# A graph network's first steps gather raw node features and transform them on the chip while the node table is made

## The chip, the cores and the metric

One core of a Trainium2 chip runs the whole program in one launch. The metric is the device time of one execution in microseconds (us). The profile is one further execution, recorded by the hardware profiler, with its own time. Engines are named as follows: TensorE (PE) multiplies matrices, VectorE (DVE) and ScalarE (ACT) work elementwise, GpSimd (POOL) issues gathers here, SyncE (SP) issues plain transfers. ScalarE can issue transfers too, on a queue of its own.

## The reference

Two layers of message passing over 6250 nodes with 128 features and 106250 edges. The first layer, which the change touches, is in essence:

```python
xs = s @ W_up0 / 32 ** 0.5                            # node features: scalar part
xv = einsum('nmc,mk->nkc', v, W_up1) / 32 ** 0.5      # and vector part
h = silu(emb(edge_length) @ mlp_w0 + mlp_b0)          # weights of each edge by a small MLP
h = silu(h @ mlp_w1 + mlp_b1)
w = (h @ mlp_w2 + mlp_b2).reshape(-1, 4, 32)
Y1 = 3 ** 0.5 * edge_vec / norm(edge_vec)
ss, vv = xs[senders], xv[senders]                     # gather of transformed rows
m0, m1 = w[:, 0] * ss, w[:, 1] * ss * Y1
m2, m3 = w[:, 2] * vv, w[:, 3] * dot(vv, Y1) / 3 ** 0.5
out = segment_sum([m0, m3, m1, m2], receivers) @ W_out / 64 ** 0.5 / 16
x = layernorm(x + out)
```

The transform by `W_up0` and `W_up1` is linear and acts on each node's row by itself, so it can be done before the gather (once for each node) or after it (once for each edge). The second layer gathers from tables made of the new `x` and is untouched.

## The kernel before

The edges are sorted by receiver and cut into 832 tiles of 128, eight tiles to a step, 104 steps. Four slots hold gathered rows (`gx`) and their indices (`idx`), so step j uses slot j mod 4. The first layer has two blocks, `prepare` and `edges0`; at the end of a block all five engines wait for each other.

`prepare` does these things side by side, each engine in the order in which its code stands, as a wait on any engine holds up all that is written behind it there:

- **The node table.** Transposed features (`x_t`, seven groups of 896 nodes) are loaded; TensorE multiplies them by `w_up` (`node_rows`, line 600), ScalarE copies the result with its factor into `tab` (line 432), SyncE stores it as `node0` in memory (line 390). The seven areas for `x_t` are borrowed: one from the edge vectors' place, two from the sums, four from the gather slots.
- **The embedding of the lengths.** VectorE splits the lengths into three bf16 parts (lines 525 to 531), SyncE stores them, between the stores of the table, and loads them back in another layout (`narrow`, line 407). TensorE spreads them over rows (`widen`, line 609), ScalarE squares each product (`square`, line 439) and takes one exponential over the first six squares and one over the last seven (`power`, line 444).
- **The first MLP steps.** From the first exponential on, TensorE and ScalarE take turns: `first` (line 622), SiLU, `layer0_second` (line 194), SiLU, `layer0_third` (lines 703 and 705), and so again for the next step (SiLU at line 189).
- **Norms of the edge vectors.** SyncE loads the vectors once all stores of the table have landed (lines 410 and 411). VectorE, which first converts receivers and starts (lines 554 to 563, loaded behind `narrow` by SyncE), squares and sums them (lines 569 and 571); ScalarE takes the root (line 471), VectorE the reciprocal and the products (lines 580 to 583), then the keys of the rows (lines 585 to 590).
- **The first gathers.** GpSimd makes constants, the last of them the identity (line 504), waits for all seven stores of the table (line 506) and then issues the gathers of steps 0 to 2 from `node0` (line 655), one for each tile.

SiLU, Exp and Sqrt each need another table of ScalarE's; a switch shows as a table load. Before the change the order is Exp, SiLU, Sqrt, SiLU, Exp.

`edges0` is a loop of 26 passes over four steps each: VectorE waits for a step's gathers (`landed`), multiplies the rows with the MLP's output and the vectors (lines 723 to 739), ScalarE scales the components (line 747), TensorE sums by receiver with a one-hot matrix (line 1020) and goes on with the MLP of later steps. SyncE reloads the indices of a slot once its gathers have landed (line 806), the first ones by `early_idx` at the block's start.

## Time and profile before

| | us |
|---|---|
| median of 3 runs | 2836.31 (2825.33 to 2840.16) |
| the profiled execution | 2829.68 |
| its span, first to last instruction | 2827.8 |
| end of the block `prepare` in it | 56.7 |
| mean granted TensorE clock | 0.807 of 2.4 GHz |

Busy shares over the span are 71% for TensorE, 52% for VectorE, 47% for ScalarE and 57% for GpSimd; they are means over stages with different limits. A row of the timeline gives start, duration, engine, line, operation, output and inputs, the count of merged instructions and, in brackets, the idle time just before with what ended it. "issue" there is time in which nothing that the profile shows was waited for, and "remote" a release that it can't place.

### The profile page before, as it was taken

How to read it: one execution, taken by the hardware profiler on the slowest of the kernel's cores; microseconds unless marked ns; L12 is line 12 of the kernel's file. 1: busy time of each engine (PE TensorE's matmuls, PEld its weight loads, DVE VectorE, ACT ScalarE, POOL GpSimd, SP SyncE). 2: the span in 40 equal slices, each digit the busy share in tenths (PEclk: the TensorE clock that was granted, in tenths of full speed). 3: DMA queues.
4: the chain of work that ended last, by engine and by line, in shares of the span. 5: the costliest groups of instructions: out<-in, count | busy, mean ns of one | idle time of the engine just before them, and what ended most of it. 6: DMA issues, size and time to landing. Idle time of an engine off the chain costs nothing. (4 is left out here: it accounts for less than half of the span.)

```text
span 2827.8 us, 43589 instructions
## 1 busy us (share of the span) xinstructions
PE 2001.7 (71%) x9979; PEld 1565.3 (55%) x9979; DVE 1473.6 (52%) x3716; ACT 1326.0 (47%) x4373; POOL 1605.2 (57%) x1691
## 2 busy tenths in 40 slices
PE   6678878788787878788756656655656566665666
PEld 3455656566555656556545545555555555555555
DVE  6454444344344444344335337665566666665657
ACT  5456555466565556565514324333343434333344
POOL 6545656556555556555544555566556656656653
PEclk6788988889888889898878787777777777777778
DMA  8211222222222222222235543343343334333432
GB/s 261 71 32 50 58 60 63 55 61 64 55 63 61 57 60 64 55 61 62 66 114 160 135 123 91 90 97 88 84 96 94 90 92 95 91 92 90 96 82 62
DMA packets 220621, 236.11 MB, mean 83 GB/s; under 512 B 72861, under 2 KB 162889, under 8 KB 220140
## 3 DMA queue, kind: packets, MB, share of 16 engines
q0 software_dynamic: 53184, 109.45, 16.6%
q1 hardware_dynamic: 79419, 70.25, 8.1%
q10 hardware_dynamic: 87968, 55.87, 7.8%
q8 instruction: 16, 0.26, 0.0%
q14 instruction: 34, 0.27, 0.0%
HBM read 190.83 MB, written 44.57 MB: 83 GB/s over the span
## 5 line engine op out<-in xcount | busy, mean ns | idle before, releaser
L655 POOL DMA_INDIRECT gx<-node_d,idx x831 | 805.0, 969 | 595.6 <-issue 251.5
L655 POOL DMA_INDIRECT gp<-p_tab_d,idx x831 | 788.5, 949 | 590.1 <-issue 240.2
L1020 PEld LDWEIGHTS ps_a<-hot,msg 128*128 128x128 f32 x3324 | 465.1, 218 | 362.3 <-issue 341.6
L1020 PE MATMUL ps_a<-hot,msg 128*128 128x128 f32 x3324 | 507.2, 308 | 197.8 <-issue 109.2
L747 ACT ACTIVATE msg<-ws,y 128x32 f32<-128x32 f32 x2448 | 542.0, 311 | 13.6 <-issue 10.1
L2050 PE MATMUL ps_e<-win,hot_x 128*128 128x129 f32 x1664 | 330.3, 370 | 293.8 <-issue 175.9
L2050 PEld LDWEIGHTS ps_e<-win,hot_x 128*128 128x128 f32 x1664 | 303.3, 276 | 318.0 <-issue 202.3
L723 DVE TENSOR_TENSOR ws<-ps_w,gx 128x256 f32<-128x256 f32 (+1 forms) x105 | 44.3, 422 | 542.1 <-remote 450.8
L189 ACT ACTIVATE h<-ps_h,b 128x512 f32<-128x512 f32 x208 | 141.6, 681 | 320.3 <-remote 188.1
L1935 ACT ACTIVATE hid<-hid,score 128x128 f32<-128x128 f32 x832 | 277.5, 393 | 10.1
L2187 DVE TENSOR_TENSOR hot_x<-key_row,ps_s 128x1024 f32<-128x1024 bf16 x104 | 126.4, 1216 | 296.9 <-remote 261.8
L2139 PE MATMUL ps_g<-hot,hid 128*128 128x128 f32 x1664 | 234.7, 294 | 51.8 <-issue 49.5
L2139 PEld LDWEIGHTS ps_g<-hot,hid 128*128 128x128 f32 x1664 | 227.1, 209 | 66.6 <-issue 57.3
L705 PE MATMUL ps_w<-w,h 128*128 128x256 f32 x832 | 245.3, 444 | 5.7 <-issue 5.4
L705 PEld LDWEIGHTS ps_w<-w,h 128*128 128x128 f32 x832 | 171.8, 217 | 85.0 <-issue 61.3
L2232 DVE TENSOR_TENSOR hid<-ps_e,gp 128x387 f32<-128x387 f32 (+1 forms) x312 | 143.1, 509 | 81.2 <-remote 60.0
L1931 ACT ACTIVATE score<-hid 128x3 f32<-128x3 f32 (+1 forms) x312 | 60.6, 194 | 251.4 <-issue 146.1
L1169 DVE TENSOR_TENSOR acc<-acc,ps_a 128x256 f32 x105 | 44.3, 422 | 201.2 <-remote 129.9
L2145 PE MATMUL ps_s<-hot_n,sc 128*128 128x128 f32 x416 | 78.6, 314 | 97.0 <-issue 76.1
L1016 PE MATMUL ps_h<-emb,w 16*128 16x512 f32 x202 | 128.2, 717 | 22.7 <-ACT h L189 22.6
L2209 DVE TENSOR_TENSOR acc<-acc,ps_g 128x128 f32 x416 | 119.4, 287 | 31.0 <-issue 17.6
L2195 DVE TENSOR_TENSOR hot<-ps_s,key 128x1024 f32<-128x1024 f32 x104 | 126.5, 1216 | 6.0 <-issue 5.8
(292 smaller groups left out, 2417.9 us busy)
## 6 DMA issues: line engine op xcount, KB each, us to landing
win<-q_tab_d ACTq DMA_DIRECT2D x408, 64.5 KB
key_row<-key_row_d ACTq DMA_DIRECT2D x100, 256.0 KB
gx<-node_d,idx POOLq DMA_INDIRECT x831
gp<-p_tab_d,idx POOLq DMA_INDIRECT x831
p_tab_d<-acc SPq DMA_DIRECT2D x23, 516.0 KB
q_tab_d<-unit_area SPq DMA_DIRECT2D x36, 258.0 KB
q_tab_d<-acc SPq DMA_DIRECT2D x5, 774.0 KB
emb<-emb_d SPq DMA_DIRECT2D x102, 32.0 KB
```

Source lines behind the costliest of these rows:

```text
L189: e.activation(mlp[f"h{layer}"][:], mlp["ps_h"][:], ACT.Silu, bias=w[f"b{layer - 1}"][:]).then_inc(ok, 1)
L655: e.indirect_dma_start(out=buf[:, h, t, :], out_offset=None, in_=table, in_offset=bass.IndirectOffsetOnAxis(ap=idx[:, h, t:t + 1], axis=0) ...
L705: last = e.matmul(ps_w[:, 2 * t:2 * t + 2, :], h2[:, t * P:(t + 1) * P], w["w2"][:], start=False, stop=t % 2 == 1)
L747: last = e.activation(self.cols[1][:, tile, c, :], self.ws[:, tile, :], ACT.Copy, scale=y[:, c:c + 1])
L1016: e.matmul(ps_h[:], w["w0"][:], emb[:, h, :], start=True, stop=True).then_inc(h1_mm, 1)
L1020: last = e.matmul(ps_a[:, h, b, :], msgs[h].tile(t, b), hot[:, h, t, :], start=t == tiles.start, stop=t == tiles.stop - 1)
L1935: last = e.activation(hid[:, h, t, 0:H], hid[:, h, t, 0:H], ACT.Relu, scale=score[:, h, t:t + 1])
L2050: last = e.matmul(ps_e[:, q, at:at + PW], hot_x[:, h, t, :], win[:, h, t // 2, :], start=True, stop=True)
L2139: e.matmul(ps_g[:, h, t // 2, :], hid[:, h, t, 0:H], hot[:, h, t, :], start=t % 2 == 0, stop=t % 2 == 1)
L2187: e.tensor_tensor(hot_x[:, h].rearrange("p t n -> p (t n)"), key_row[:, h, :], part.to_broadcast([P, TPS * P]), ALU.is_equal).then_inc(hx_ ...
L2195: e.tensor_tensor(hot[:, h], spread(iota[:, 0:P], 1, TPS), spread(k["key"][:, tiles], 2, P), ALU.is_equal).then_inc(hot_ok, 1)
L2232: e.tensor_tensor(hid[:, h, mine, :], ps_e[:, q, 0:n * PW].rearrange("p (t n) -> p t n", t=n), gp[:, u, mine, :], ALU.add).then_inc(pre_ok, 1)
```

## The change

Steps 0 and 1 (`RAW = 2`) no longer gather from the table. Their sixteen tiles are gathered from the input `x` itself, as soon as indices and identity are there, in four chunks of four tiles. Each chunk is then turned on TensorE (`turn`, four transposes), copied out by ScalarE (`turn_out`), multiplied by `w_up` (`raw_rows`) and copied back into its gather slot with the factor (`raw_out`). Chunks 0 and 1 stand ahead of the widening products, chunk 2 around the first MLP product and chunk 3 around the second SiLU pair. Step 2 still gathers from the table. To make room, two of the `x_t` areas move from the gather slots to the place of the embedding.

Besides, the parts of the lengths and `narrow` are stored and loaded by ScalarE's queue, between its copies of the table; receivers and starts are loaded by that queue at the very start; the vectors' load is issued behind the last store of the table without waiting until it has landed; the Sqrt stands ahead of the first SiLU (so the tables go Exp, Sqrt, SiLU, Exp); the indices of steps 4 and 5 are loaded in `prepare` rather than in `edges0`. Semaphore counts of slots 0 and 1 start four tiles lower (`whole_step`).

```diff
-        x_t += [w["gx"][:, u].rearrange("p t f -> p (t f)")[:, 0:XT] for u in range(SLOTS)]
+        x_t += [emb[:, n * XT:(n + 1) * XT] for n in range(2)]
+        x_t += [w["gx"][:, u].rearrange("p t f -> p (t f)")[:, 0:XT] for u in range(RAW, SLOTS)]
+        turned = acc[:, at + cols + 6 * TILES:at + cols + 6 * TILES + 4 * P]
...
+        raw_landed = [sem for u in range(RAW) for sem in (raw_in[u], w["landed"][u])]
+        raw_tiles = [w["gx"][:, c // 2, 4 * (c % 2):4 * (c % 2) + 4, :] for c in range(2 * RAW)]
+        ps_turn, ps_raw = (ps_m[:, 1, 4 * b:4 * b + 4, :] for b in range(2))
...
             @block.sync
                 load_rows_t(e, 0, 0, SPLIT)
                 load_rows_t(e, by_sync[0])
+                for u in range(RAW):
+                    load_idx(u)
                 e.dma_start(length, a["length"].rearrange("e (q n) -> (e q) n", q=WIDE)).then_inc(ld_len, 16)
...
+                for g in range(NG):
                     e.wait_ge(tab_ok, g + 1)
                     e.dma_start(node0_g[:, g * GRP:(g + 1) * GRP, :], tab[g]).then_inc(tab_st, 16)
-                store_rows(0)
-                store_rows(1)
-                store_part(0)
...
-                e.wait_ge(len_st, 16 * 3)
-                e.dma_start(narrow, dram["length"]).then_inc(ld_len, 16)
-                e.dma_start(dst_i[:], a["dst"]).then_inc(ld_dst, 16)
-                e.dma_start(start_i, a["start"][:, 0:LTILES // 2].to_broadcast([P, LTILES // 2])).then_inc(ld_dst, 16)
-                e.wait_ge(tab_st, 16 * NG)
                 e.dma_start(vec, a["vec"]).then_inc(ld_vec, 16)
...
                 store_powers(e, dram, k, emb_st, 0)
+                for u in range(RAW):
+                    for sem in (raw_in[u], w["landed"][u]):
+                        e.wait_ge(sem, 16 * 4)
+                    e.dma_start(w["idx"][:, u, :], a["src"].bitcast(u32)[:, (SLOTS + u) * TPS:(SLOTS + u + 1) * TPS])\
+                        .then_inc(w["idx_in"][u], 16)
...
             @block.scalar
+                e.dma_start(dst_i[:], a["dst"]).then_inc(ld_dst, 16)
+                e.dma_start(start_i, a["start"][:, 0:LTILES // 2].to_broadcast([P, LTILES // 2])).then_inc(ld_dst, 16)
...
+                def turn_out(c):
+                    e.wait_ge(raw_mm, 2 * c + 1)
+                    e.activation(turned, ps_turn.rearrange("p t f -> p (t f)"), ACT.Copy).then_inc(raw_ok, 1)
+
+                def raw_out(c):
+                    e.wait_ge(raw_mm, 2 * c + 2)
+                    e.activation(raw_tiles[c], ps_raw, ACT.Copy, scale=float(MUL) ** -0.5).then_inc(raw_ok, 1)
...
-                for g in range(NG):
+                for g in range(3):
                     node_rows(g)
+                store_part(0)
+                node_rows(3)
+                store_part(1)
+                node_rows(4)
+                store_part(2)
+                for g in range(5, NG):
+                    node_rows(g)
+                e.wait_ge(len_st, 16 * 3)
+                e.dma_start(narrow, dram["length"]).then_inc(ld_len, 16)
+                for c in range(2):
+                    turn_out(c)
+                    raw_out(c)
                 for s in range(early):
                     square(s)
                 power(0)
+                turn_out(2)
                 square(early)
                 square(early + 1)
+                raw_out(2)
+                e.wait_ge(norm_ok, 1)
+                e.activation(norm2[:], norm2[:], ACT.Sqrt, scale=1.0 / 3.0).then_inc(root_ok, 1)
                 e.preload_act_table(ACT.Silu)
                 layer0_silu(e, w, mlp, 1, 1)
...
                 square(early + 4)
-                e.wait_ge(norm_ok, 1)
-                e.activation(norm2[:], norm2[:], ACT.Sqrt, scale=1.0 / 3.0).then_inc(root_ok, 1)
-                e.preload_act_table(ACT.Silu)
                 layer0_silu(e, w, mlp, 1, 2)
                 square(early + 5)
+                turn_out(3)
                 layer0_silu(e, w, mlp, 2, 2)
+                raw_out(3)
                 square(early + 6)
                 power(1)
...
             @block.gpsimd
+                for u in range(RAW):
+                    e.wait_ge(w["idx_in"][u], 16)
+                    e.sem_inc(gate, 1)
+                    for c in range(2):
+                        gather_step(e, w["idx"], a["x"], w["gx"], dict([(u, raw_landed[2 * u + c])]), u, range(4 * c, 4 * c + 4))
                 e.wait_ge(tab_st, 16 * NG)
                 e.sem_inc(gate, 1)
-                for u in range(SLOTS - 1):
+                for u in range(RAW, SLOTS - 1):
...
             @block.tensor
+                def turn(c):
+                    e.wait_ge(raw_landed[c], 16 * 4)
+                    if c == 0:
+                        e.wait_ge(g_own, 8)
+                        e.wait_ge(tab_ok, NG - 1)
+                    for t in range(4):
+                        last = e.transpose(ps_turn[:, t, :], raw_tiles[c][:, t, :], k["ident"][:])
+                    last.then_inc(raw_mm, 1)
+
+                def raw_rows(c):
+                    e.wait_ge(raw_ok, 2 * c + 1)
+                    for t in range(4):
+                        last = e.matmul(ps_raw[:, t, :], turned[:, t * P:(t + 1) * P], w_up[:], start=True, stop=True)
+                    last.then_inc(raw_mm, 1)
+
+                for c in range(2):
+                    turn(c)
+                    raw_rows(c)
                 for s in range(early + 2):
                     widen(s)
...
+                turn(2)
                 e.wait_ge(mlp_ok, 1)
                 e.wait_ge(tab_ok, NG)
                 e.wait_ge(exp_ok, 1)
                 first(0)
+                raw_rows(2)
                 widen(early + 2)
...
                 widen(early + 5)
+                turn(3)
                 layer0_second(e, w, mlp, 2)
+                raw_rows(3)
                 widen(early + 6)
...
+def whole_step(u):
+    return 16 * (TPS - 4 if u < RAW else TPS)
...
-                for u in range(SLOTS - 2):
-                    early_idx(u)
                 store_powers(e, dram, k, mlp["emb_st"], 1)
```

## Rows read from the trace of the kernel before

**Rows 1.** The page: its head, and two of the costliest groups (busy, mean ns, idle before).

```profile
span 2827.8 us, 43589 instructions
...
L747 ACT ACTIVATE msg<-ws,y 128x32 f32<-128x32 f32 x2448 | 542.0, 311 | 13.6 <-issue 10.1
...
L723 DVE TENSOR_TENSOR ws<-ps_w,gx 128x256 f32<-128x256 f32 (+1 forms) x105 | 44.3, 422 | 542.1 <-remote 450.8
```

**Rows 2.** The preparation block's own line: durations in ns, first and last start in us.

```profile
L370 DVEq EVENT_SEMAPHORE  x2: 21/21/21, 55.6 to 56.7; - x2
L370 ACTq EVENT_SEMAPHORE  x2: 17/17/17, 56.3 to 56.7; - x2
L370 SPq EVENT_SEMAPHORE  x2: 17/262/508, 56.5 to 56.7; - x2
L370 POOLq EVENT_SEMAPHORE  x2: 17/17/17, 56.5 to 56.6; - x2
```

**Rows 3.** Timeline, ScalarE and TensorE in the preparation.

```profile
27.70 0.61 PE L609 MATMUL ps_h<-acc,of_row 48*128 48x512 bf16 x1 [10.91 <-DMA acc<-length_d]
...
32.02 2.76 ACT L444 ACTIVATE acc<-acc 128x3072 f32<-128x3072 f32 x1
...
34.93 2.04 PE L622 MATMUL ps_h<-acc,w 16*128 16x512 f32 x2 [2.28 <-ACT acc L444]
...
37.25 0.69 ACT L189 ACTIVATE h<-ps_h,b 128x512 f32<-128x512 f32 x1
...
41.38 1.28 ACT L471 ACT_TABLE_LOAD   x1
...
41.80 3.78 PE L705 MATMUL ps_w<-w,h 128*128 128x256 f32 x8
...
42.68 0.90 ACT L471 ACTIVATE norm<-norm 128x832 f32<-128x832 f32 x1
...
47.63 0.69 ACT L189 ACTIVATE h<-ps_h,b 128x512 f32<-128x512 f32 x1 [2.75 <-PE ps_h L622]
...
53.06 3.19 ACT L444 ACTIVATE acc<-acc 128x3584 f32<-128x3584 f32 x1
```

**Rows 4.** Timeline, GpSimd: last constant, first and sixteenth gather.

```profile
10.62 0.90 POOL L504 TENSOR_SCALAR_AFFINE_SELECT ident<-ident 128x128 f32<-128x128 f32 x1 [0.17 <-POOL ident L503]
...
24.37 1.16 POOL L655 DMA_INDIRECT gx<-node_d,idx  x1 [12.86 <-issue]
...
45.96 0.95 POOL L655 DMA_INDIRECT gx<-node_d,idx  x1 [0.30 <-issue]
```

**Rows 5.** Timeline, VectorE: receivers' conversion and the norms' sum.

```profile
29.24 0.60 DVE L554 CAST dstf<-dst_i 128x848 f32<-128x848 int32 x1 [7.46 <-DMA startf<-in_start]
...
36.74 2.75 DVE L571 TENSOR_REDUCE norm<-acc 128x832 f32<-128x2496 f32 x1
```

**Rows 6.** Timeline, SyncE's queue: the vectors' load and the next that waits for it.

```profile
23.38 0.33 SPq L411 DMA_DIRECT2D acc<-in_vec  x1
...
32.99 0.33 SPq L415 DMA_DIRECT2D acc<-in_dst_row  x1
```

**Rows 7.** Transfers: count, KB each, median us from issue to landing.

```profile
gx<-in_x_t SPq DMA_DIRECT2D x3, 448.0 KB, 8.4
...
length_d<-acc SPq DMA_DIRECT2D x3, 208.0 KB, 5.2
...
x_d<-acc SPq DMA_DIRECT2D x1, 64.0 KB, 2.3
```

**Rows 8.** Windows: us, busy PE, PEld, DVE, ACT, POOL, clock, DMA share, GB/s.

```profile
20.00:25.00 5.00, 0.00 (x0) 0.00 (x0) 1.71 (x3) 0.00 (x0) 0.63 (x1) 0.50 1.18 325
...
35.00:40.00 5.00, 4.94 (x7) 1.03 (x7) 4.96 (x5) 4.06 (x6) 4.09 (x4) 0.50 1.04 317
```

**Rows 9.** Timeline of the edge loop's first pass.

```profile
65.03 0.32 ACT L747 ACTIVATE msg<-ws,y 128x32 f32<-128x32 f32 x1 [0.73 <-issue]
...
85.22 3.78 PE L1020 MATMUL ps_a<-hot,msg 128*128 128x128 f32 x16
```

32 lines of the change are left out of this document (15 added, 17 removed).

## The prediction

> **What bounds the kernel now.** I read the page first [rows 1]: the span is 2827.8 us, and in the first layer's edge loop VectorE waits long for TensorE (450.8 us "remote" in front of one product alone), not for GpSimd's gathers. The change leaves that loop's work alone and touches the preparation ahead of it. So the question is when the loop may start, and I went to the line of the preparation's block, whose rows are the engines' arrivals at its end [rows 2]: VectorE 55.6, ScalarE 56.3, GpSimd and SyncE 56.5; all leave at 56.7. It is a near tie. The timeline of the stretch then shows why each is late.
>
> GpSimd waits for the stored table: it is free at 10.62 + 0.90 = 11.52, its first gather starts at 24.37, the sixteenth at 45.96, so 21.59 / 15 = 1.44 us each [rows 4]. Step 0 to 2 are 24 gathers, which fill the time to the block's end.
>
> ScalarE and TensorE hand work to each other [rows 3]: the lengths land at 27.70 (first widening product), six squares, one exponential (32.02 to 34.78), first-layer product (34.93, 2.04), SiLU at 37.25, second product, SiLU, third product, SiLU at 47.63 (which waited 2.75 for TensorE), and a last exponential from 53.06 to 56.25. From the first SiLU to the end are 19.0 us.
>
> The DMA engines are full: their share is 1.18 at 20 to 25 us and 1.04 at 35 to 40, and the granted clock is 0.50 (1.2 GHz) in both windows [rows 8].
>
> **The change part by part.** Sums stand against the profiled execution (2829.68 us, span 2827.8).
>
> *Gathers (GpSimd).* Sixteen now need only the indices and start at about 12.0; 24 end at 12.0 + 24 x 1.44 = 46.6, ten us before the old end. This alone gains nothing, as ScalarE arrives 0.2 us earlier than GpSimd did. After the block, step 3's gathers start at the block's end as before.
>
> *Raw tiles in front of the lengths (TensorE).* Two chunks of four tiles are turned and transformed in program order before the first widening product, which therefore waits for the eighth gather. That starts at 12.0 + 7 x 1.44 = 22.1. The trace of before has no landing time for a gather of 64 KB (128 rows of 128 floats). The bounds are a 64 KB store in a quiet stretch, 2.3 us, and a 448 KB load in the crowded start, 8.4 us; nearest is the 208 KB store in the same crowd, 5.2 [rows 7], and for a third of its bytes I take 4.0: landed at 26.1 (24.4 to 30.5). Then four transposes, a ScalarE copy, four products. At 0.50 clock a 128-column f32 pass takes 3.78 / 16 = 0.236 us [rows 9], a product is two passes (16 rows for 8 tiles), a transpose one: 0.95 + 0.69 (a 128x512 pass from PSUM, as the SiLU's [rows 3]) + 1.89 = 3.5. The first widening comes at 29.6 instead of 27.70: **+1.9** (+0.2 to +6.3). Its lengths are no later than that: their load now goes out some 1 us earlier by ScalarE's queue, and whatever that gains waits behind the raw tiles.
>
> *Between the exponential and the first SiLU (ScalarE).* Before: 34.78 to 37.25, 2.5 us, of which the first product's 2.04 hides a table load. Now the third chunk's products stand behind the first product, and the chunk's second copy, the Sqrt and its two loads stand ahead of the SiLU: 0.15 + 2.04 + 1.89 + 0.69 = 4.77, Sqrt with its load 1.28 + 0.90, SiLU's load 1.28: 8.2 us. **+5.8** (+3.9 if the products ran at full clock). Its cover was the wait in front of the SiLU at 47.63: there the Sqrt and its second load stood from 41.38 [rows 3], while TensorE did the third product. The load that falls away lay in the same gap, so it gains nothing.
>
> That the Sqrt waits for the norms here costs no more: VectorE's 7.5 us wait for the receivers [rows 5] goes, the vectors' load is issued at about 19 instead of 23.38 (its landing took up to 9.6 us: the next issue on that queue waits for it at 32.99 [rows 6]), so the norms (5.75 us of squares and sum, ending at 39.49 [rows 5]) are ready at 35 to 38; ScalarE asks at 34.78 + 1.9 + 4.8 = 41.5. VectorE gets its root at 43.7, as it did before (43.6), and arrives at 55.7 again.
>
> *Behind the first SiLU.* The fourth chunk's transposes stand between a widening product and the second-layer product: about 0.7 us not covered by the SiLU beside it. Its products run behind that second-layer product (1.89) and the copy behind them, while the last square used to follow after 0.6: 1.89 + 0.69 - 0.6 = 2.0. **+2.7** (+1.2 at full clock).
>
> *Queues.* ScalarE issues two more loads ahead of its first pass, three stores that wait for VectorE's parts with the table's copies 3 to 6 behind them, and `narrow`, at 0.33 us each [rows 6]; the table's copies end about 1 us later, hidden by the wait for the raw tiles, and 1 us more if that wait goes. SyncE's queue loses these issues; its two index loads move from behind the block to ahead of its end, where it waits anyway. Receivers and starts (636 KB) now go out at the very start and push table inputs back by about 2 us at the 325 GB/s of [rows 8]; TensorE's products there run at ScalarE's pace and take it up.
>
> Sum: 1.9 + 5.8 + 2.7 = **10.4 us later**: ScalarE ends at 66.6, the loop starts at 67.1. Nothing behind it is shortened. 2829.68 + 10.4 = 2840. That execution is 6.6 below the median of the three runs; over all four executions (2825.33, 2829.68, 2836.31, 2840.16) the mean is 2832.9, and on that I put it: **2843 us**, +0.3%. A measurement here tells about 0.5% (14.2 us) from no change, so my forecast is no change that can be measured, on the slow side.
>
> The Trainium skill (Trainium Kernel Development and Optimization, Key Constraints) says that DMAs of the Sync, Scalar and GpSimd queues run on the same 16 engines, and that issuing from several saves only issue time. It speaks against the move of the lengths; in before all of them went by one queue, so no row shows whether it holds here, and the result that it gives stands below.
>
> **Rivals.**
>
> *Queue rule: the lengths land later.* If a second queue brings nothing while the engines are full [rows 8], the eight raw gathers (0.5 MB) and the receivers (0.64 MB) go ahead of the lengths: 1.15 MB at 325 GB/s is 3.5 us, less the 1 us earlier issue, so 30.2 instead of 27.70, and with two index loads issued ahead of the lengths' first load (0.33 us each, as the issues of [rows 6]) 30.9. Then the first part is +3.2 instead of +1.9: +11.7, 2845. For it: shares above 1.0. Against: a queue of its own lets the lengths pass the table's stores, behind which a part took 5.2 us to land [rows 7]. This would be the result by the page named above.
>
> *Slower: the raw tiles land late.* The eighth gather holds up TensorE, and with it everything on ScalarE, one for one. Its place is the wait ahead of the second chunk's transposes; it decides from a landing 7.8 us after its start (first widening at 33.4; sum 14.2). At the upper bound of 8.4 the sum is 14.8, and each 0.3 us on a gather's pace adds 2.1: 2848 to 2852. For it: the full DMA engines, and loads in that crowd at 8.4 [rows 7]. Against: a gather is small, and GpSimd's own queue need not stand behind the table's stores.
>
> *The clock stays up.* If the raw products keep TensorE at 2.4 GHz, the chain behind the first SiLU loses half of three products of 2.04 and one of 3.78 us [rows 3], -5.0, and the three parts of the sum lose 1.4, 2.0 and 1.5: +0.5, 2833. Against: at 35 to 40 us TensorE was busy for 4.94 of 5 us and the granted clock stayed at 0.50 [rows 8].
>
> *The loop's code lies elsewhere.* ScalarE, TensorE, SyncE and GpSimd have more or fewer instructions ahead of the edge loop. In the first pass ScalarE issued single activations with pauses of 0.73 us in between [rows 9]; in the whole run its component copies lose 10.1 us to issue [rows 1]. One pause more or less in each of the 26 passes is 19 us: 2862 or 2824, either way. The Trainium skill (Runtime: NRT & Kernel Launch, Instruction fetch mechanics) says a taken branch out of the fetched window stalls for a fetch; the trace names no fetch. Against: these pauses are mostly hidden in waits for TensorE.
>
> **How the numbers follow.** Forecast (5 to 14 us later) 54%, clock up 10%, queue rule 8% (half beyond 14.2), late tiles 12% (beyond), code moved 14% (half each way), mere scatter 2%. Slower: 4 + 12 + 7 + 1 = 24%; faster: 7 + 1 = 8%; same 68%. Range: the lower bounds at full clock (about +1) on the fastest execution give 2826, the upper (+14.8) on the slowest 2855; the moved code widens it to 2823 to 2860.
>
> **What would show it.** Right: GpSimd's first gather near 12; first widening product at 28 to 31, waited for by a gather; first SiLU at 43 to 47 with two table loads ahead of it; last exponential ending at 63 to 69; ScalarE last at the block's end. Wrong: a block's end at or before 57, a clock of 1.00 between 20 and 60 us, SiLU waiting for the norms, or a loop whose length from block to block differs by over 8 us.

## The result: faster by 1.3%, against the forecast

The changed kernel takes 2797.15 us (median, 2780.55 to 2812.99) where the kernel before takes 2838.28 (2823.64 to 2843.63) on the same chip: ratio **0.9865, 95% interval 0.9835 to 0.9895**. The forecast of 2843 us, no change on the slow side, was wrong, and the time lies far outside its range of 2823 to 2860. On another chip the same comparison gave 0.9965 (0.9925 to 1.0005; e5 below).

The profiled execution took 2799.57 us with a span of 2797.8, against 2829.68 and 2827.8. Its page, in the columns of [rows 1]:

```profile
span 2797.8 us, 43740 instructions
...
L1078 PE MATMUL ps_a<-hot,msg 128*128 128x128 f32 x3324 | 510.7, 312 | 150.8 <-remote 71.2
L778 DVE TENSOR_TENSOR ws<-ps_w,gx 128x256 f32<-128x256 f32 (+1 forms) x105 | 44.2, 421 | 606.1 <-remote 492.9
L802 ACT ACTIVATE msg<-ws,y 128x32 f32<-128x32 f32 x2448 | 541.0, 311 | 9.2 <-issue 5.7
```

One more group of its trace:

```profile
L1227 DVE TENSOR_TENSOR acc<-acc,ps_a 128x256 f32 x105 | 44.3, 422 | 90.8 <-issue 40.2 <-PE ps_a L1078 32.0 <-remote 18.4
```

The page of the kernel before:

```profile
L1020 PE MATMUL ps_a<-hot,msg 128*128 128x128 f32 x3324 | 507.2, 308 | 197.8 <-issue 109.2
...
L1169 DVE TENSOR_TENSOR acc<-acc,ps_a 128x256 f32 x105 | 44.3, 422 | 201.2 <-remote 129.9
```

Busy times are as before (L802 541.0 against 542.0 in [rows 1]). TensorE's sums of messages (L1078, before L1020) wait less, 150.8 us against 197.8. VectorE's wait ahead of `ws` grew, from 542.1 [rows 1] to 606.1 us, but its wait for these sums (L1169, now L1227) fell from 201.2 to 90.8, so that the two together are 46.4 us shorter.

Where the time went is read from the blocks' ends. The changed kernel's preparation ends here (columns of [rows 2]):

```profile
L378 ACTq EVENT_SEMAPHORE  x2: 17/17/17, 67.8 to 68.1; - x2
L378 SPq EVENT_SEMAPHORE  x2: 17/17/17, 68.0 to 68.1; - x2
```

and its first layer's loop ends here:

```profile
L861 SPq EVENT_SEMAPHORE  x2: 17/17/17, 1404.9 to 1405.0; - x2
```

against the same block in the kernel before:

```profile
L801 SPq EVENT_SEMAPHORE  x2: 17/17/17, 1442.9 to 1443.1; - x2
```

| us | before | after | difference |
|---|---|---|---|
| preparation, to the block's end | 56.7 | 68.1 | **+11.4** |
| first layer's loop | 1386.4 | 1336.9 | **-49.5** |
| second layer | 1384.7 | 1392.7 | +8.0 |

The preparation did what the forecast said (+10.4). The loop, of which the forecast said that nothing is shortened, lost 49.5 us with the same work in it. The second layer's +8.0 lies within the scatter: over the eight profiles on chips of this speed (the two kernels, e9 to e14) it took 1380.0 to 1405.3 us, 1380.0 to 1393.7 in kernels with before's order of the preparation and 1381.9 to 1405.3 with after's.

**Inside the loop.** One product on VectorE, `ws`, marks each step. Up to step 16 the loop takes 9.7 us less (219.2 to 209.5), from step 16 to 101 it takes 38.2 less (1126.6 to 1088.4), behind that 1.5 less. The first of these is no more than scatter: in the eight profiles that stretch takes 208.2 to 224.0 us in before's order and 209.5 to 219.5 in after's. The usual step (the median) is 12.55 us in both kernels. But in the kernel before, one step in twelve comes early and the next late; the timeline of VectorE there (start, duration in us):

```profile
527.18 0.42 DVE L723 TENSOR_TENSOR ws<-ps_w,gx 128x256 f32<-128x256 f32 x1 [6.58 <-remote]
...
539.82 0.42 DVE L723 TENSOR_TENSOR ws<-ps_w,gx 128x256 f32<-128x256 f32 x1 [5.91 <-remote]
...
546.54 0.42 DVE L723 TENSOR_TENSOR ws<-ps_w,gx 128x256 f32<-128x256 f32 x1 [0.70 <-PE ps_w L705]
...
570.04 0.42 DVE L723 TENSOR_TENSOR ws<-ps_w,gx 128x256 f32<-128x256 f32 x1 [0.42 <-PE ps_w L705]
...
584.20 0.42 DVE L723 TENSOR_TENSOR ws<-ps_w,gx 128x256 f32<-128x256 f32 x1 [6.33 <-remote]
```

Steps of 12.6, 6.7, 23.5 and 14.2 us. The pair in the middle takes 30.2, two usual steps 25.1: some 5 us lost, 7 with the step behind it. There are seven such pairs (steps 25, 37, ... 97). The changed kernel has none; the same stretch there:

```profile
544.57 0.42 DVE L778 TENSOR_TENSOR ws<-ps_w,gx 128x256 f32<-128x256 f32 x1 [6.43 <-remote]
...
558.74 0.42 DVE L778 TENSOR_TENSOR ws<-ps_w,gx 128x256 f32<-128x256 f32 x1 [6.80 <-PE ps_w L760]
...
572.61 0.42 DVE L778 TENSOR_TENSOR ws<-ps_w,gx 128x256 f32<-128x256 f32 x1 [6.66 <-remote]
...
585.18 0.42 DVE L778 TENSOR_TENSOR ws<-ps_w,gx 128x256 f32<-128x256 f32 x1 [5.87 <-remote]
```

Here two steps in twelve take 14.2 and 13.9, and no step from 16 to 101 takes more. Over the 85 steps the time above 85 usual ones is 59.6 us before and 21.5 after: 38.1, the whole difference of this stretch. The seven pairs with the step behind each hold 45.4 us of it before, the same 21 steps 12.2 after.

**What GpSimd does in the pair.** The timeline of GpSimd in the kernel before (in brackets the idle time ahead of a gather):

```profile
540.66 0.95 POOL L655 DMA_INDIRECT gx<-node_d,idx  x1 [2.18 <-remote]
543.46 0.95 POOL L655 DMA_INDIRECT gx<-node_d,idx  x1 [1.85 <-issue]
...
560.97 0.95 POOL L655 DMA_INDIRECT gx<-node_d,idx  x1 [0.30 <-issue]
```

Between two gathers of a step GpSimd rests 0.30 us. Once in 96 gathers (12 steps, three of the loop's passes of four) it rests 1.85 us behind a step's first gather. Here that is in the third step of a pass (gathers 113, 209, 305, ...). In the step with that rest TensorE's signal for `w` comes here 5.9 us after its gathers began, where 11 to 12 are usual (counts below); so `ws`, which starts 0.02 us (median) behind that signal, is early at 546.54, 5.9 after 540.66, GpSimd finds its next wait met, and it issues 16 gathers in one run, 540.66 to 561.92. During that run TensorE comes almost to a stop:

```profile
551.86 1.27 PE L1020 MATMUL ps_a<-hot,msg 128*128 128x128 f32 x9
554.17 0.27 PE L1020 MATMUL ps_a<-hot,msg 128*128 128x128 f32 x1 [1.04 <-issue]
556.30 0.37 PE L1020 MATMUL ps_a<-hot,msg 128*128 128x128 f32 x1 [1.86 <-issue]
559.11 0.37 PE L1020 MATMUL ps_a<-hot,msg 128*128 128x128 f32 x1 [2.44 <-issue]
...
564.05 1.27 PE L1020 MATMUL ps_a<-hot,msg 128*128 128x128 f32 x2 [1.03 <-issue]
...
566.22 3.78 PE L705 MATMUL ps_w<-w,h 128*128 128x256 f32 x8
```

These are single products with rests of 1 to 2.4 us that have no releaser. From 554 to 560 us it is busy for 1.01 us of 6, and the granted clock has left the upper of its two levels (columns of [rows 8]):

```profile
548.00:554.00 6.00, 5.13 (x36) 4.20 (x35) 0.49 (x2) 3.75 (x14) 4.48 (x6) 1.00 0.20 52
554.00:560.00 6.00, 1.01 (x3) 0.86 (x3) 0.00 (x0) 0.00 (x0) 4.47 (x6) 0.60 0.17 46
```

The product of the late step then takes 3.78 us at the lower level. The clock alone does not set the two kernels apart, as it falls in the changed kernel's stretch too (0.50 from 551 to 557 us). In the changed kernel the long rest falls into a pass's fourth step (gathers 217, 313, 409, ...) and is followed by an ordinary wait:

```profile
545.41 0.94 POOL L710 DMA_INDIRECT gx<-node_d,idx  x1 [2.71 <-remote]
548.21 0.94 POOL L710 DMA_INDIRECT gx<-node_d,idx  x1 [1.86 <-issue]
...
560.88 0.94 POOL L710 DMA_INDIRECT gx<-node_d,idx  x1 [4.24 <-PE ps_h L195]
```

So GpSimd issues eight gathers and stops, and TensorE's signals come out there. Counted from step 16 to 101, from the first of a step's eight gathers to the signal: for `w` it takes 11 to 12 us, when the eight have just been issued, in 66 of 84 recorded cases before and 73 of 85 after; for the second product in 64 of 80 and 70 of 85. Before, the other 18 for `w` are six of 5.9 to 8.6 us, all in steps with the long rest, seven of 17.0 to 18.2, all in the step behind one, and five of 13.0 to 13.3. After, none is below 11 or above 13.3 us. The second layer has its long rest at the same gathers in both kernels. What this shows is an association; the experiments test what makes it.

### The profile page after: what moved, and what is told of

Same layout as the page of the kernel before. It is cut to its first block and busy times, and to the rows that moved or that the text cites. A ratio compares the mean times of both kernels' runs of the same rounds, so it can differ in the third digit from the quotient of the medians.

```text
span 2797.8 us, 43740 instructions
## 1 busy us (share of the span) xinstructions
PE 2015.2 (72%) x10027; PEld 1575.1 (56%) x10027; DVE 1470.2 (53%) x3716; ACT 1327.4 (47%) x4380; POOL 1603.5 (57%) x1691
## 5 line engine op out<-in xcount | busy, mean ns | idle before, releaser
L710 POOL DMA_INDIRECT gx<-node_d,idx x815 | 787.0, 966 | 553.6 <-issue 231.6
L1078 PEld LDWEIGHTS ps_a<-hot,msg 128*128 128x128 f32 x3324 | 469.2, 221 | 317.8 <-issue 291.5
L1078 PE MATMUL ps_a<-hot,msg 128*128 128x128 f32 x3324 | 510.7, 312 | 150.8 <-remote 71.2
L2108 PE MATMUL ps_e<-win,hot_x 128*128 128x129 f32 x1664 | 336.9, 375 | 290.6 <-issue 174.1
L802 ACT ACTIVATE msg<-ws,y 128x32 f32<-128x32 f32 x2448 | 541.0, 311 | 9.2 <-issue 5.7
L778 DVE TENSOR_TENSOR ws<-ps_w,gx 128x256 f32<-128x256 f32 (+1 forms) x105 | 44.2, 421 | 606.1 <-remote 492.9
L2197 PE MATMUL ps_g<-hot,hid 128*128 128x128 f32 x1664 | 226.1, 288 | 33.7 <-issue 32.1
L2197 PEld LDWEIGHTS ps_g<-hot,hid 128*128 128x128 f32 x1664 | 220.5, 205 | 45.8 <-issue 37.7
L760 PE MATMUL ps_w<-w,h 128*128 128x256 f32 x832 | 235.6, 432 | 0.0
L1074 PE MATMUL ps_h<-emb,w 16*128 16x512 f32 x202 | 135.2, 753 | 16.3 <-ACT h L190 16.3
L2203 PEld LDWEIGHTS ps_s<-hot_n,sc 128*128 128x128 f32 x416 | 63.3, 212 | 115.7 <-issue 78.4
```

The lines of the kernel that those rows point to most:

```text
L710: e.indirect_dma_start(out=buf[:, h, t, :], out_offset=None, in_=table, in_offset=bass.IndirectOffsetOnAxis(ap=idx[:, h, t:t + 1], axis=0) ...
L760: last = e.matmul(ps_w[:, 2 * t:2 * t + 2, :], h2[:, t * P:(t + 1) * P], w["w2"][:], start=False, stop=t % 2 == 1)
L802: last = e.activation(self.cols[1][:, tile, c, :], self.ws[:, tile, :], ACT.Copy, scale=y[:, c:c + 1])
L1074: e.matmul(ps_h[:], w["w0"][:], emb[:, h, :], start=True, stop=True).then_inc(h1_mm, 1)
L1078: last = e.matmul(ps_a[:, h, b, :], msgs[h].tile(t, b), hot[:, h, t, :], start=t == tiles.start, stop=t == tiles.stop - 1)
L2108: last = e.matmul(ps_e[:, q, at:at + PW], hot_x[:, h, t, :], win[:, h, t // 2, :], start=True, stop=True)
```

## The experiments

Eighteen kernels ran, each compared with the kernel before on its chip. Chips differ: on the three chips of e1 to e4, e5 to e8 and e17 to e18 the kernel before took 2780 to 2785 us (usual step 12.3 to 12.45 in the kernels there), on those of e9 to e12 and e13 to e16 2844 and 2822 (step 12.53 to 12.6 in e9 to e14), near the 2838 of the first comparison. Compared are therefore ratios, and lengths within one chip or between chips of this second speed. In the tables, "rest" is the place of GpSimd's long rest in a pass, "pairs" the early and late steps among steps 25 to 101.

**Code place on TensorE (e1 to e4).** The rival of the moved code: 194 waits that are already met move the code of TensorE's loops in the kernel before, 318 in the changed kernel, and in e3 and e4 these loops begin at an aligned place in both.

```diff
                 for g in range(NG):
                     node_rows(g)
+                for _ in range(194):        # 318 in e2
+                    e.wait_ge(ld_up, 16)
```

```diff
+                e.addr_align(256, offset=0, max_nops=0)   # e3, e4: ahead of TensorE's four loops
                 with e.Fori(0, LAG) as i:
```

> The kernel before, with 97 more instructions on TensorE (194 waits on a semaphore that has long been reached, two to an instruction) behind its table products, where it waits for the lengths. Nothing else changes: no raw gathers, no moved queue. TensorE's code then lies behind the preparation exactly 97 instructions further, as in the changed kernel. Place theory (the changed kernel gains because TensorE's loop code lies elsewhere): the block ends near 57 as before, the first layer's loop takes about 1337 us as in the changed kernel, and the four pauses of 1.1 to 2.5 us between weight loads in every third pass are gone: 2786 us (2778 to 2798). Order theory (the gain comes from the raw gathers, the earlier start of the pipeline or the moved queues): 2838 us, loop 1386, pauses still there.

> The changed kernel, with 159 more instructions on TensorE at the same place (waits on a semaphore that has long been reached). 97 + 159 = 256, so TensorE's loop code lies as in the kernel before, counted in blocks of 256 instructions; everything else is as changed. Place theory, if the place within 256 instructions is what counts: the late block end (68) and the old loops together, 2838 + 11 = 2849 us (2838 to 2860), with the four pauses in every third pass back. Order theory: 2797 us, at most 4 more for the padding.

> The changed kernel, with the head of TensorE's four edge loops (two in each layer) put at the start of a block of 256 instructions. Place theory: the loops' times change by tens of us in either direction; the layer-0 body of 436 instructions then crosses one block boundary a pass instead of two, so I expect no more pauses than in the changed kernel: 2760 to 2800 us. Order theory: 2797 us, loops unchanged to 5 us.

> The kernel before, with the head of TensorE's four edge loops put at the start of a block of 256 instructions, as in e3. With the loops' place made equal, e3 less e4 is what the change itself does. Place theory: the preparation's 11.4 us alone (block end 68.1 against 56.7), so e4 is 8 to 14 us faster than e3. Order theory: e4 is slower than e3 by 41 us, as before against after.

| | ratio, 95% | preparation | first loop | rest | pairs |
|---|---|---|---|---|---|
| e1, before's order | 0.9983 (0.9943 to 1.0022) | 56.9 | 1333.1 | third step | 6 |
| e2, after's order | 1.0018 (0.9979 to 1.0058) | 80.2 | 1332.6 | fourth | 1 |
| e3, after's order | 0.9984 (0.994 to 1.0027) | 68.6 | 1348.8 | fourth | 2 |
| e4, before's order | 0.9996 (0.995 to 1.0043) | 56.2 | 1353.3 | third | 7 |

Neither moving TensorE's code nor putting it in one place moves the rest or the pairs: they stay with the order of the preparation. The code's place on TensorE is not what makes them. The run of e1 alone would have misled: its loop came out as short as e2's, with its pairs, of which two are slight (11.6 and 14.0 us, 11.1 and 14.4). On this chip no run shows a gain of the change, so the times of e1 to e4 decide nothing; the pattern does.

**More gathers in the preparation (e5 to e8).** If gathers are counted, extra ones should move the rest. Eight or sixteen gathers into a slot not yet used, waited for, close GpSimd's preparation; e5 is the changed kernel itself.

```diff
+                for n in range(8):          # 16 in e7
+                    e.indirect_dma_start(out=w["gx"][:, SLOTS - 1, n % TPS, :], out_offset=None, in_=dram["node0"],
+                        in_offset=bass.IndirectOffsetOnAxis(ap=w["idx"][:, SLOTS - 2, n % TPS:n % TPS + 1], axis=0),
+                    ).then_inc(spare, 16)
+                    if n % TPS == TPS - 1:
+                        e.wait_ge(spare, 16 * (n + 1))
```

> The changed kernel as it is, beside the kernel before, again. In the four runs so far no kernel with the order of before or of after differed from before by more than the interval (2774 to 2784 against 2783 us), and a step of the first layer's loop took 12.33 us where the first traces show 12.53. Gain theory: ratio 0.9865 (0.983 to 0.990) again. Pause theory (below): the changed kernel's loop is 20 to 50 us shorter in its trace than that of before, ratio 0.985 to 0.993. Chance theory (the two patterns come and go from run to run): ratio 0.995 to 1.005.

> The changed kernel with 8 more gathers on GpSimd ahead of the block's end (rows that are overwritten later; GpSimd is idle there). Pause theory: in each layer GpSimd makes one longer pause (1.86 us instead of 0.31) between two gathers, once in 96 gathers. It comes at gather 17, 113, 209 ... counted from 0 in before, and at 25, 121, 217 ... in after, that is in a pass's third step in before and in its fourth in after, and that place decides whether TensorE's next steps come out of order (one step 6 us early, the next 11 late, 7 times). Eight more gathers put the pause into the third step again: the layer-0 loop gets 15 to 45 us longer than in e5, the out-of-order steps return in every third pass. If the place isn't what counts: within 0.5% of e5.

> As e6 with 16 more gathers: pause theory puts the pause into the second step of a pass; the block ends some 2 us later. Loop between e5 and e6, but steady: the same pattern in each of the seven pauses. Otherwise within 0.5% of e5.

> The kernel before with 8 more gathers ahead of the block's end; GpSimd is on the path there, so the block ends 10 to 12 us later. Pause theory: the pause moves to the second step, as in e7, and the loops of e7 and e8 agree to 10 us while those of before and e5 do not: 2760 to 2850 by the chip. Otherwise: before + 11 us (+0.4%).

| | ratio, 95% | preparation | first loop | rest | pairs |
|---|---|---|---|---|---|
| e5, after | 0.9965 (0.9925 to 1.0005) | 68.2 | 1340.0 | fourth | 0 |
| e6, after + 8 | 0.998 (0.9948 to 1.0012) | 69.4 | 1342.3 | second | 5 |
| e7, after + 16 | 0.9991 (0.9957 to 1.0024) | 71.3 | 1344.6 | second | 4 |
| e8, before + 8 | 0.9999 (0.9966 to 1.0033) | 70.3 | 1348.5 | second | 6 |

The extra gathers moved the rest, and pairs came back in the changed kernel: the place of the rest can be set by what GpSimd issues ahead, and with it the pairs come and go. A plain count fails, as 8 and 16 extra gathers lead to the same step of a pass. e8 also shows that a later end of the preparation (70.3 us) does not take the pairs away. The times do not tell the four apart; in the profiles the stretch from step 16 to 101 goes the way of the pairs, 1089.4 us in e5, 1096.1, 1097.3 and 1105.9 in e6 to e8.

**A wait ahead or in each pass (e9 to e12).** In e6 to e8 GpSimd also waits for the landing of its gathers; the theory was that such a wait restarts the count.

```diff
+                    if u == 1:                        # e9, before: ahead of step 1's first gathers
+                        e.wait_ge(w["landed"][0], 16 * TPS)
```

```diff
+                for sem in raw_landed[2:]:            # e10, after: ahead of step 2's first gathers
+                    e.wait_ge(sem, 16 * 4)
```

```diff
             for h in range(slots):
...
+                if h == 0:                            # e11 (after), e12 (before): in each pass of both loops
+                    e.wait_ge(landed[slots - 1], i * (16 * TPS))
```

> The kernel before; GpSimd waits for the landing of its first 8 gathers before it issues the ninth. In e6 to e8 the long pause came 17 gathers after a point where GpSimd had waited for its gathers to land (gathers 49, 57, 49 = 32, 40, 32 + 17, and every 96 from there). Pause theory: the pause then comes at gather 25, 121, 217 ..., the fourth step of a pass, as in the changed kernel; no or at most two out-of-order steps behind the first passes instead of six or seven, the stretch from step 16 to step 101 takes 1080 to 1092 us (before on a chip like this: 1104, 1080), block end 2 to 3 us later; ratio 0.990 to 0.998. If the pause follows another count, it stays at 17 and nothing changes but the 2 to 3 us: 1.001.

> The changed kernel; GpSimd waits for the landing of its 16 raw gathers before the third step's. Pause theory: pause at gather 33, 129, 225 ..., the first step of a pass, the one place not yet seen; GpSimd has 22 us of idle time behind it, so the block ends as before at 68. The out-of-order steps tell whether the first place is like the fourth (ratio to before 0.993 to 0.998) or like the second and third (0.998 to 1.003).

> The changed kernel; at the head of each pass of its gather loop, in both layers, GpSimd waits for the landing of the last pass's gathers, which is past by then (it waits for TensorE there anyway). If such a wait restarts the count of 96, the pause never comes (32 gathers a pass): 7 pauses and their out-of-order steps go in each layer, step 16 to 101 takes 85 x 12.36 = 1051 us and a few (1052 to 1070) instead of 1089, the same in the second layer: 2725 to 2760, ratio 0.978 to 0.992. If the count goes on, the pauses stay as in the changed kernel, ratio 0.996.

> The kernel before with the same wait in each pass. Without pauses before and after differ by the preparation alone: by the pause theory e12 is then faster than e11 by the 11.4 us that the changed preparation takes longer, less what the first passes give back (3 to 10 us): 2 to 10 us faster. If the pauses stay, e12 is like before (ratio 1.0) and slower than e11 by 0 to 20 us.

| | ratio, 95% | preparation | first loop | rest | pairs |
|---|---|---|---|---|---|
| e9, before | 0.9984 (0.9949 to 1.002) | 56.8 | 1379.2 | third | 7 |
| e10, after | 0.9877 (0.9836 to 0.9919) | 67.7 | 1346.3 | fourth | 0 |
| e11, after | 0.9878 (0.9817 to 0.9938) | 67.3 | 1350.5 | fourth | 0 |
| e12, before | 0.9975 (0.9943 to 1.0006) | 56.6 | 1388.8 | third | 7 |

No wait moved the rest, though e9's and e10's stopped GpSimd for 6.2 and 5.9 us, so this theory fell. The gain of the change was there again: e10 and e11 are 1.2% faster than before with no pairs, e9 and e12 are not.

**The parts of the change (e13, e14).** e13 is the kernel before with the queue moves alone: receivers, starts, the lengths' parts and `narrow` on ScalarE's queue, no raw gathers. e14 is the changed kernel with these moves undone.

```diff
 # e13, ScalarE, against before (e14 takes these out of after)
+                e.dma_start(dst_i[:], a["dst"]).then_inc(ld_dst, 16)
-                for g in range(NG):
+                for g in range(3):
                     node_rows(g)
+                store_part(0)
...
+                e.dma_start(narrow, dram["length"]).then_inc(ld_len, 16)
```

> The kernel before with the queue moves alone: receivers, starts, the lengths' stores and their load back go by ScalarE's queue as in the changed kernel; no raw gathers, Sqrt where it was. If the moved queue work is what puts GpSimd's long pause into the fourth step of a pass (gathers 217, 313, ... instead of 113, 209, ...), the pattern of e5, e10 and e11 comes: no out-of-order steps, 1085 to 1098 us from step 16 to step 101. If the raw gathers do it, the pattern of before, e9 and e12 stays (pauses at 113, 209, ...; seven out-of-order pairs; 1104 to 1126 us), ratio 0.997 to 1.002.

> The changed kernel with the queue moves undone: raw gathers and the new order on TensorE and ScalarE stay, receivers, starts and lengths go by SyncE's queue again, in its old order. If the raw gathers place the pause: pauses at 217, 313, ..., no out-of-order steps, ratio 0.986 to 0.997 (by the chip). If the queues do: 113, 209, ..., seven pairs, and with the late block end 1.000 to 1.005.

| | ratio, 95% | preparation | first loop | rest | pairs |
|---|---|---|---|---|---|
| e13, queues alone | 1.0001 (0.997 to 1.0033) | 60.9 | 1367.0 | third | 7 |
| e14, without queue moves | 0.9914 (0.9883 to 0.9946) | 69.4 | 1346.5 | fourth | 0 |

The rest in e13, at the same gather of the run as before:

```profile
534.38 0.94 POOL L650 DMA_INDIRECT gx<-node_d,idx  x1 [2.87 <-PE ps_h L194]
537.18 0.94 POOL L650 DMA_INDIRECT gx<-node_d,idx  x1 [1.86 <-issue]
...
545.93 0.94 POOL L650 DMA_INDIRECT gx<-node_d,idx  x1 [0.30 <-issue]
```

The run of eight that began at 534.38 is followed without a stop by the next at 545.93. The queue moves bring no change that can be measured. The rest of the change brings the gain and costs the preparation, 69.4 where the queue moves alone make 60.9: the raw gathers, with their products and copies and the new place of the Sqrt, which no run takes apart. Over the profiles on chips of this speed, the first loop takes 1367.0 to 1388.8 us in before's order (before, e9, e12, e13) and 1336.9 to 1350.5 in after's (after, e10, e11, e14), with no overlap; from step 16 to 101 alone it is 1120.7 to 1126.6 against 1087.5 to 1096.9.

**A stop in every run of gathers (e15, e16).** If it is unbroken runs of gathers that hold TensorE up, a stop in the middle of each step's run should make the place of the long rest worthless, and the change with it. GpSimd issues four gathers, waits until they have landed, and issues four more, in both layers' loops.

```diff
-                gather_step(e, idx, table, buf, landed, h)
+                gather_step(e, idx, table, buf, landed, h, range(TPS // 2))
+                e.wait_ge(landed[h], i * (16 * TPS) + 64)      # e15, first layer: whole_step(h) - 64
+                e.sem_inc(gate, 1)
+                gather_step(e, idx, table, buf, landed, h, range(TPS // 2, TPS))
```

> The changed kernel; in every pass of the gather loop, in both layers, GpSimd waits in the middle of a step's eight gathers until the first four have landed (a pause of about 1.5 us in each run instead of one in 96 gathers). Held-signal theory (in the traces TensorE's signals of the weight product and of the second-layer product come 11 to 12 us after a run of gathers began, when it has ended, and some 6 us earlier in the long pause): a pause in every run lets them pass in every step, a run is then 9.7 + 1.5 = 11.2 us with no wait behind it, and a step takes 11.3 to 11.7 us instead of 12.4 to 12.5: layer 0 is 60 to 100 us shorter, ratio 0.96 to 0.98 or, if the second layer does the same, less. If GpSimd's time is simply on the loop: +1.5 us a step, 104 steps, ratio 1.05 or more for one layer. If neither: ratio as the changed kernel.

> The kernel before with the same half runs. With a pause in every run the place of the one long pause can no longer matter, so by the pause theory e16 and e15 have the same layer-0 loop to 5 us and e16 is faster by what the preparation costs (up to 11 us). If the gain of the changed kernel has nothing to do with the pauses, e15 stays 0.3 to 1.2% faster than e16.

| | us | ratio, 95% | preparation | first loop | second layer |
|---|---|---|---|---|---|
| e15, after | 2663.08 (2659.02 to 2666.23) | 0.942 (0.9369 to 0.9471) | 68.6 | 1275.0 | 1320.8 |
| e16, before | **2642.64** (2637.82 to 2645.26) | **0.9346** (0.9296 to 0.9397) | 55.5 | 1275.6 | 1312.4 |

Both are much faster than either kernel, and e16, which is before with one wait more, is 20.4 us below e15, which is the change with it. In one profile of each, their first loops differ by 0.6 us, where e13's and e14's on the same chip differ by 20.5: with a stop in each run, no gain of the loop from the change is left. Of the 21.0 us between the two spans the dearer preparation is 13.1, the second layer 8.4 and the first loop -0.5. The page of e16, to be read beside [rows 1], and its GpSimd:

```profile
span 2643.5 us, 43829 instructions
...
L726 DVE TENSOR_TENSOR ws<-ps_w,gx 128x256 f32<-128x256 f32 (+1 forms) x105 | 44.0, 419 | 274.7 <-remote 222.4
```

```profile
426.46 0.94 POOL L655 DMA_INDIRECT gx<-node_d,idx  x1 [2.30 <-DMA gx<-node_d,idx]
427.70 0.95 POOL L655 DMA_INDIRECT gx<-node_d,idx  x1 [0.30 <-issue]
...
438.44 0.94 POOL L655 DMA_INDIRECT gx<-node_d,idx  x1 [2.31 <-issue]
```

VectorE's wait ahead of `ws` falls from 542.1 to 274.7 us. The step of 11.3 to 11.7 us that e15's expectation gave was a miss: the usual one is 12.41 there and 12.24 in e16. The rows say why: GpSimd now stops once for each step, in its middle, and no longer at its end, where the signal it waits for has come in the meantime. From 426.46 to 438.44 are eight gathers of 1.25 and 2.0 of waiting beyond the usual 0.30, so 11.98 of the step are GpSimd's own. The gain came from elsewhere. Against e13, which has before's loop and ran on the same chip, steps 16 to 101 take 1047.4 us instead of 1120.7, of which 46 are uneven steps (7.5 us above 85 usual ones, 53.6 in e13) and 27 the 0.32 us on a usual step; up to step 16 it is 187.2 instead of 208.2.

**A stop without a landing (e17, e18).** To tell the stop from the wait for landed gathers, the wait in e16 was replaced by 19 or 35 waits that are already met.

```diff
-                e.wait_ge(landed[h], i * (16 * TPS) + 64)
+                for _ in range(19):                            # 35 in e18
+                    e.wait_ge(idx_in[h], 16)
```

> The kernel before, with 19 waits that are already met (some 0.04 us each by the preparation of the kernel with 318 of them, 12 us longer) between the fourth and the fifth gather of each step of both loops: GpSimd stands still for about 1.0 us instead of 0.30 us, with no landing to wait for. Theory 'any stop of GpSimd's gathers lets TensorE's signals out': the time falls at least as far as with the 2.3 us wait for landings (2643 us, ratio 0.935), and as the steps of that kernel were 8 x 1.25 + 2.3 = 12.2 us, they come to 10.7 to 11.5 us (TensorE is busy for 10.5 us a step): about 2500 to 2600 us. Rival 'it is the wait for the landed gathers': with none, the steps stay at 12.5 us, the pairs of an early and a late step stay, and the time is that of before (ratio 0.99 to 1.01). Rival 'a stop has to be as long as the 1.86 us one': as before too, and the kernel with 35 waits differs.

> The same with 35 waits that are already met: a stop of about 1.6 us. Theory 'any stop': 8 x 1.25 + 1.3 = 11.3 us a step at the least, about 2550 to 2640 us, some 60 us over the kernel with 19 waits. Rival 'it is the wait for the landed gathers': ratio 0.99 to 1.01. Rival 'a stop has to be as long as the 1.86 us one': the kernel with 19 waits stays at before's time and this one falls to between 2550 and 2650 us.

Measured: 2795.86 us, ratio 1.0043 (1.0005 to 1.0082), and 2777.99, ratio 0.9994 (0.996 to 1.0028); the rest in the third step, seven pairs in both (two of e18's with a late step of only 15.2 us). It looks like the rival, but the stop did not come about. The fourth and the fifth gather of e17:

```profile
432.54 0.94 POOL L655 DMA_INDIRECT gx<-node_d,idx  x1 [0.30 <-issue]
433.79 0.94 POOL L655 DMA_INDIRECT gx<-node_d,idx  x1 [0.30 <-issue]
```

The idle time is 0.30 as everywhere (0.31 at the most ahead of any fifth gather from step 4 to 102, in e18 too), so the met waits opened no gap; a likely reason, which no row shows, is that they were passed while GpSimd still worked on the gather before. These two runs leave the question open; they show that a few dozen more instructions between gathers neither help nor cost much.

**What stays open.** Why TensorE's signals come out when GpSimd stops, and why it issues single products during a long run, no run shows. Why the long rest lets them out early in a pass's third or second step and not in its fourth is open as well, and so is what the rest is and why it falls on gather 113, 217 or 145: the extra gathers moved it, and waits did not. In the traces of before and after, no packet of the two instruction queues falls between 332 and 1334 us, so a fetch of code is not seen there.

## Why the prediction was wrong

The step that failed is the sentence "Nothing behind it is shortened". It priced the loop as the same work in the same order, and the loop lost 49.5 us. In its place the runs showed that what the preparation gathers first sets where in a pass GpSimd makes its long rest, and that with that place go seven torn pairs of steps or none (e13 and e14: seven and none; e6 and e7: pairs again in the changed kernel when extra gathers move the rest; e15 and e16: loops alike when every run has a stop). How the rest's place makes the pairs is shown only as far as TensorE's early and late signals. The first view was read with half its content, too: VectorE's 450.8 us of waiting [rows 1] led to "not GpSimd's gathers". The row's "remote" names no engine; the wait is for TensorE's signal, as the prediction said, but the signal itself went with these gathers' runs. A list of step lengths over the loop, or TensorE's 197.8 us of idle ahead of its sums, could have led there; neither stands among the prediction's rows. The prediction's own sign of being wrong, a loop that differs by over 8 us, did show.

The terms of the preparation, by their order:

- *Gathers.* First at 11.45 (forecast 12.0), the last of 24 ends at 46.10 (46.6). Right.
- *Raw tiles in front of the lengths.* First widening product at 31.78, where 29.6 was said: **+4.1 instead of +1.9**, inside its bounds but not by its way. Its weights waited 0.65 us for the lengths, not for a gather. Their load went out at 24.95 and not at 20.87, 4.1 us later where the prediction had it 1 us earlier, as it stands behind ScalarE's last copy of the table, which started at 24.95 instead of 16.82 (said: about 1 us later). That copy had 2.79 us of idle ahead of it, though TensorE's last product for it ends at 21.46 in the profile. This looks like the loop's late signals beside gathers, but no run tests it here. The raw tiles' last product ends at 31.42, so they alone would have cost almost as much; they too had waited for ScalarE, whose first copy of a chunk starts at 25.76, behind the table's. The queue moves cost as much by themselves: e13, with no raw tiles, has its first widening product at 31.81. Before, then after:

```profile
16.82 0.92 ACT L432 ACTIVATE y<-ps_w 128x896 f32<-128x896 f32 x1 [0.65 <-PE ps_w L600]
20.87 0.32 SPq L407 DMA_DIRECT2D acc<-length_d  x1
```

```profile
24.95 0.92 ACT L428 ACTIVATE y<-ps_w 128x896 f32<-128x896 f32 x1 [2.79 <-remote]
24.95 0.33 ACTq L479 DMA_DIRECT2D acc<-length_d  x1
```

- *Between the exponential and the first SiLU.* From 38.86 to 47.21 are 8.35 us (8.2 said). Right, with two table loads ahead of the SiLU. That the norms would be ready at 35 to 38 was wrong: the vectors' load, behind the store of that late copy, is issued at 26.25, not 19, and their sum ends at 42.46, 1.2 us before ScalarE asked. The cover held, but barely.
- *Behind the first SiLU.* From 47.21 to the last exponential's end at 67.72 are 20.5 us, before 19.0: **+1.5 instead of +2.7**.

```profile
31.78 0.10 PEld L641 LDWEIGHTS ps_h<-acc,of_row 48*128 48x128 bf16 x1 [0.65 <-DMA acc<-length_d]
31.78 0.60 PE L641 MATMUL ps_h<-acc,of_row 48*128 48x512 bf16 x1 [0.36 <-issue]
...
36.09 2.77 ACT L440 ACTIVATE acc<-acc 128x3072 f32<-128x3072 f32 x1
...
43.70 1.28 ACT L491 ACT_TABLE_LOAD   x1
45.00 0.90 ACT L491 ACTIVATE norm<-norm 128x832 f32<-128x832 f32 x1
45.91 1.28 ACT L492 ACT_TABLE_LOAD   x1
47.21 0.69 ACT L190 ACTIVATE h<-ps_h,b 128x512 f32<-128x512 f32 x1
...
64.53 3.19 ACT L440 ACTIVATE acc<-acc 128x3584 f32<-128x3584 f32 x1
```

These rows of the changed kernel's timeline answer to [rows 3]; the sum of what they show is +11.5, of the forecast +10.4, at the block's end +11.4. ScalarE's last exponential, which SyncE waits for, ends the block, as said. So the cost was real: it is most of what e16 saves over e15. That the sum came so near is in part luck, as +4.1 for +1.9 and +1.5 for +2.7 partly cancel.

Of the rivals, the queue rule came closest in the preparation by its numbers: lengths at 30.9 and +11.7, where 31.78 and +11.4 were measured. Its way was not this one, as the load took no longer than before (6.8 us from issue to the first product in both) and was late by its issue. The clock was at its lower level from 30 to 60 us, as said, but not ahead of that: from 20 to 25 us, with the last products of the table and the first transposes, it was 1.00, a sign that the prediction had named as wrong, and from 25 to 30 0.72:

```profile
20.00:25.00 5.00, 2.09 (x18) 1.68 (x16) 4.58 (x11) 0.97 (x2) 3.78 (x5) 1.00 0.97 371
...
35.00:40.00 5.00, 3.22 (x8) 1.41 (x8) 3.26 (x5) 4.97 (x6) 3.78 (x5) 0.50 0.99 320
...
50.00:55.00 5.00, 4.76 (x12) 2.69 (x11) 4.97 (x6) 1.26 (x2) 0.00 (x0) 0.50 0.00 0
```

The rival of the moved code had the place right, a loop that changes with nothing changed in it, and 7% for it on the fast side. Its mechanism fell for TensorE: e1 to e4 moved that engine's code and the pairs stayed. The Trainium skill (Runtime: NRT & Kernel Launch, Instruction fetch mechanics) says that a taken branch out of the fetched window waits for a fetch. In the loop's main stretch, 332 to 1334 us, the trace has no packet of an instruction queue, so no run shows that here. The code of the other engines was not moved by itself.

## What to carry to other kernels

List the step lengths of a steady loop before calling it untouched: one step in twelve that is out of line shows a coupling, and an edit elsewhere can remove or move it. Where GpSimd issues long runs of gathers beside TensorE's work, try a stop inside each run: here one wait gave 6.5%, nearly five times what the change gave, and with it the change was a loss of 0.8%. And test such a coupling with the cause made equal in both kernels (e15, e16), since single profiles of one order's loop scatter by 14 to 22 us.

## What the runs showed of the hardware

- GpSimd rests 1.86 us instead of 0.30 once in 96 gathers, in every kernel here with unbroken runs; in e16, with a wait of 2.3 us in each run, none stands out.
- While GpSimd issued 16 gathers without a stop (540.66 to 561.92 us), TensorE fell to 1.01 us of work in 6, with rests that have no releaser. In the usual step its signal for `w` comes 11 to 12 us after the first of eight gathers, when the last has been issued (66 of 84 and 73 of 85).
- The kernel before took from 2780 to 2844 us (medians) on the chips of these runs; the usual step of it and of the kernels near it went from 12.3 to 12.6 us. The change's ratio was 0.9965 on a chip of the first kind (e5, interval up to 1.0005) and 0.9865 on one of the second, 0.9877 and 0.9878 with a wait more (e10, e11) and 0.9914 without its queue moves (e14).
